# A graph network's middle rounds set half a round apart, with other engines for the head products and another order on ScalarE

## The edit

Sums by head: the two products of messages and weights move from GpSimd to VectorE, behind the one-hots of the same iteration; the copy of the weights into the message rows moves from GpSimd to ScalarE, with a semaphore of its own. GpSimd is left with the index row. Middle: a half works on the first part of one round (up to the gates) and on the second part of the round before, in an order written for each engine; one half runs ahead of the loop and one behind it. Second edge pass: ScalarE scales an iteration's source rows ahead of its one-hots.

```diff
--- before.py
+++ after.py
@@ -1114,8 +1114,8 @@
         rel = [a.sb(f"rel{h}", [P, T]) for h in range(2)]
         onehot = [a.sb(f"onehot{h}", [P, T, P]) for h in range(2)]
         wm = [a.sb(f"wm{h}", [P, T, MSG]) for h in range(2)]
-        (tables, numbered, rel_done, oh_done, wm_done, agg_done, acc_done, sp_passed) = (a.sem(n) for n in (
-            "tables", "numbered", "rel_done", "oh_done", "wm_done", "agg_done", "acc_done", "sp_passed"))
+        (tables, numbered, keys_done, rel_done, oh_done, wm_done, agg_done, acc_done, sp_passed) = (a.sem(n) for n in (
+            "tables", "numbered", "keys_done", "rel_done", "oh_done", "wm_done", "agg_done", "acc_done", "sp_passed"))
         landed = [a.sem(f"landed{h}") for h in range(2)]
         view = by_lane(keyed)
         LAND = 2 * G * 16
@@ -1141,7 +1141,7 @@
                     for h in range(2):
                         j = 2 * i + 2 + h
 
-                        hold(sp, sp_passed, (wm_done, j - 1), (rel_done, j - 1))
+                        hold(sp, sp_passed, (wm_done, j - 1), (keys_done, j - 1))
                         load(j, h)
 
             @block.gpsimd
@@ -1150,23 +1150,22 @@
                 g.iota(number[:, :], pattern=[[1, P]], base=0, channel_multiplier=0,
                        allow_small_or_imprecise_dtypes=True).then_inc(numbered, 1)
 
-                def weigh(j, h, i):
-                    pool.wait_ge(landed[h], LAND * (i + 1))
+            @block.scalar
+            def _(act):
+                s = nc.scalar
+                s.preload_act_table_set(TABLES)
+
+                def keys(j, h, i):
+                    act.wait_ge(landed[h], LAND * (i + 1))
                     if not isinstance(j, int):
-                        pool.wait_ge(agg_done, G * (j - 1))
-                    p_ = kd[h][:, :, 0:HEADS]
-                    for lo, hi in ((0, S), (S, FEAT)):
-                        n = (hi - lo) // HEADS
-                        g.tensor_tensor(wm[h][:, :, lo:hi].rearrange("p u (n c) -> p u n c", n=HEADS),
-                                        msg[h][:, :, lo:hi].rearrange("p u (n c) -> p u n c", n=HEADS),
-                                        bc(p_, 3, n), ALU.mult)
-                    g.tensor_copy(wm[h][:, :, FEAT:MSG], p_).then_inc(wm_done, 1)
-
-                weigh(0, 0, 0)
-                weigh(1, 1, 0)
-                with pool.Fori(1, QUAD_ITERS // 2) as i:
+                        act.wait_ge(agg_done, G * (j - 1))
+                    s.activation(wm[h][:, :, FEAT:MSG], kd[h][:, :, 0:HEADS], ACT.Copy).then_inc(keys_done, 1)
+
+                keys(0, 0, 0)
+                keys(1, 1, 0)
+                with act.Fori(1, QUAD_ITERS // 2) as i:
                     for h in range(2):
-                        weigh(2 * i + h, h, i)
+                        keys(2 * i + h, h, i)
 
             @block.tensor
             def _(pe):
@@ -1175,6 +1174,7 @@
                 def aggregate(j, h):
                     pe.wait_ge(oh_done, j + 1)
                     pe.wait_ge(wm_done, j + 1)
+                    pe.wait_ge(keys_done, j + 1)
                     if not isinstance(j, int):
                         pe.wait_ge(acc_done, G * (j - 1) + 1)
                     for n in range(G):
@@ -1203,6 +1203,11 @@
                     dve.wait_ge(rel_done, j + 1)
                     v.tensor_tensor(onehot[h][:, :, :], bc(number[:, :], 1, T), bc(rel[h][:, :], 2, P), ALU.is_equal)\
                         .then_inc(oh_done, 1)
+                    for lo, hi in ((0, S), (S, FEAT)):
+                        last = v.tensor_tensor(wm[h][:, :, lo:hi].rearrange("p u (n c) -> p u n c", n=HEADS),
+                                               msg[h][:, :, lo:hi].rearrange("p u (n c) -> p u n c", n=HEADS),
+                                               bc(kd[h][:, :, 0:HEADS], 3, (hi - lo) // HEADS), ALU.mult)
+                    last.then_inc(wm_done, 1)
 
                 def accumulate(j, h):
                     _, bs = nc.values_load_multi_w_load_instructions(
@@ -1274,7 +1279,7 @@
             for g in range(0, NB, per):
                 yield 4 * h + g // per, g, min(per, NB - g)
 
-        PER = 20
+        PER, FIRST = 20, 10
 
         with nc.Block() as block:
             @block.gpsimd
@@ -1323,17 +1328,19 @@
                     hold(sp, sp_passed, (sem[h]["h_done"], i + 2))
                     sp.dma_start(tr[2 * i + h], eb[h][:, :, :]).then_inc(sem[h]["stored_h"], 16)
 
-                with sp.Fori(0, TURNS - 1) as i:
-                    for h in range(2):
+                def half(i, h, more):
+                    if more:
                         load(i, h)
-                    for h in range(2):
-                        store_x(i, h)
-                    for h in range(2):
-                        store_h(i, h)
-                for h in range(2):
-                    store_x(TURNS - 1, h)
-                for h in range(2):
-                    store_h(TURNS - 1, h)
+                    store_x(i, h)
+                    store_h(i, h)
+
+                half(0, 0, True)
+                with sp.Fori(0, TURNS - 2) as i:
+                    half(i, 1, True)
+                    half(i + 1, 0, True)
+                half(TURNS - 2, 1, True)
+                half(TURNS - 1, 0, False)
+                half(TURNS - 1, 1, False)
                 for h in range(2):
                     sp.wait_ge(sem[h]["stored_x"], 16 * (TURNS + 1))
                     sp.wait_ge(sem[h]["stored_h"], 16 * (TURNS + 1))
@@ -1418,35 +1425,38 @@
                     dve.sem_inc(sem[h]["h_done"], 1)
                     divide(0, h, Chain(dve, sem[h]["chain"]))
 
-                def round_pair(i, more):
-                    c = [Chain(dve, sem[h]["chain"], i, PER) for h in range(2)]
-                    for h in range(2):
-                        c[h].n = 2
-                    for h in range(2):
-                        first_sum(i, h, c[h])
-                    for h in range(2):
-                        first_norm(i, h, c[h])
-                    for h in range(2):
-                        wide(i, h, c[h], LOW, "mapped_low").then_inc(sem[h]["ff_low"], 1)
-                    for h in range(2):
-                        wide_end(i, h, c[h])
-                    for h in range(2):
-                        gate(i, h, c[h])
-                    for h in range(2):
-                        second_sum(i, h, c[h])
-                    for h in range(2):
-                        second_norm(i, h, c[h])
-                    if more:
-                        for h in range(2):
-                            divide(i + 1, h, c[h])
-                    for h in range(2):
-                        conv_rows(i, h, c[h])
-                    for h in range(2):
-                        assert c[h].n == (PER + 2 if more else PER), c[h].n
-
-                with dve.Fori(0, TURNS - 1) as i:
-                    round_pair(i, True)
-                round_pair(TURNS - 1, False)
+                def half(i, x, j, y, more=True):
+
+                    cx, cy = (Chain(dve, sem[h]["chain"], 0 if k is None else k, PER) for h, k in ((x, i), (y, j)))
+                    cx.n, cy.n = 2, FIRST
+                    if i is not None:
+                        first_sum(i, x, cx)
+                        first_norm(i, x, cx)
+                    if j is not None:
+                        second_sum(j, y, cy)
+                    if i is not None:
+                        wide(i, x, cx, LOW, "mapped_low").then_inc(sem[x]["ff_low"], 1)
+                    if j is not None:
+                        second_norm(j, y, cy)
+                    if i is not None:
+                        wide_end(i, x, cx)
+                    if j is not None:
+                        if more:
+                            divide(j + 1, y, cy)
+                        conv_rows(j, y, cy)
+                        assert cy.n == (PER + 2 if more else PER), cy.n
+                    if i is not None:
+                        gate(i, x, cx)
+                        assert cx.n == FIRST, cx.n
+
+                half(0, 0, None, 1)
+                half(0, 1, 0, 0)
+                with dve.Fori(1, TURNS - 1) as i:
+                    half(i, 0, i - 1, 1)
+                    half(i, 1, i, 0)
+                half(TURNS - 1, 0, TURNS - 2, 1)
+                half(TURNS - 1, 1, TURNS - 1, 0, more=False)
+                half(None, 0, TURNS - 1, 1, more=False)
 
             @block.scalar
             def _(act):
@@ -1490,26 +1500,32 @@
                     inverse_root(s, c, stat[h][:, 0, :], log[h][:, 0, :]).then_inc(sem[h]["rooted2"], 1)
 
                 act.wait_ge(weights, 16 * W)
-                with act.Fori(0, TURNS) as i:
-                    c = [Chain(act, sem[h]["achain"], i, 4) for h in range(2)]
-                    for h in range(2):
-                        copy_out(i, h, "turned1", "out1")
-                    for h in range(2):
-                        root(i, h, c[h])
```

(90 more changed lines are left out.)

## The computation

```python
# attention: a is one weight per edge and head (8 heads)
a = jnp.exp(a - amax[edge_dst])
# sums by head: weighted messages per destination node
ns = jax.ops.segment_sum(vs * a[..., None], edge_dst, num_segments=n)
nv = jax.ops.segment_sum(vv * a[..., None, None], edge_dst, num_segments=n)
# middle: everything per node
ps, pv = _eq_lin(ns, nv, proj_ws, proj_bs, proj_wv)
x = node_input + _merge(ps, pv)
s2, v2 = _eq_ln(x, ln2_w0, ln2_b0, ln2_w1)
fs, fv = _eq_lin(s2, v2, f1_ws, f1_bs, f1_wv)          # wide maps, then gates
os_, ov = _eq_lin(silu(fs[:, :M0]), fv * sigmoid(fs[:, M0:]), f2_ws, f2_bs, f2_wv)
x = _layernorm(node_input + x + _merge(os_, ov))
h_s, h_v = s @ lin1_ws, einsum('nci,cd->ndi', v, lin1_wv)
# second edge pass
w = silu(edge_scalars @ fc_w1) @ fc_w2                  # five parts w1..w5
m = [w1 * es * e0, w4 * (ev . e1), w2 * es * e1, w3 * ev * e0, w5 * cross(ev, e1)]
agg = jax.ops.segment_sum(m, edge_dst, num_segments=n)
```

## Baseline

| | before |
|---|---|
| median of three runs | 13119.99 us (13105.91 to 13147.1) |
| the profiled execution | 13163.14 us, span 13161.3 us |
| granted TensorE clock, mean | 0.836 of full speed |
| PE, DVE, ACT, POOL busy | 69%, 62%, 46%, 48% |
| sums by head | about 6755 to 7805 us of the span |
| middle | about 7805 to 8690 us |
| second edge pass | about 8690 to 12950 us |

### One profiled run, no edit

The page is one execution under the profiler, slowest core; times in us unless marked ns, Lnnn a source line. Parts: engine busy times, 40 slices in busy tenths (PEclk is TensorE's granted clock), DMA queues, the critical chain, the costliest instruction groups (busy, mean ns, idle before and its releaser), DMA issues. The chain is left out here.

```text
span 13161.3 us, 200234 instructions
## 1 busy us (share of the span) xinstructions
PE 9060.5 (69%) x51550; PEld 7234.8 (55%) x51550; DVE 8173.8 (62%) x20461; ACT 6032.6 (46%) x14698; POOL 6341.3 (48%) x5659
## 2 busy tenths in 40 slices
PE   5666666666666666666537766667777777777766
PEld 3455444455455445545436765556666666666656
DVE  4556555555656555555578775556666666666654
ACT  2555555555545555555400002246555555555542
POOL 1555555555555555555438860034444444444430
PEclk7888888888888888888768876678888988988888
DMA  3222222222222222222335541134444444444443
GB/s 90 75 78 78 76 77 76 78 76 76 77 76 80 77 77 77 78 74 78 86 107 173 174 123 34 33 90 134 128 131 130 132 130 130 132 132 130 130 121 103
DMA packets 1025157, 1301.85 MB, mean 99 GB/s; under 512 B 356442, under 2 KB 662016, under 8 KB 1024516
## 3 DMA queue, kind: packets, MB, share of 16 engines
q1 hardware_dynamic: 773636, 838.93, 20.1%
q0 software_dynamic: 251136, 459.61, 13.8%
HBM read 830.83 MB, written 467.10 MB: 99 GB/s over the span
## 5 line engine op out<-in xcount | busy, mean ns | idle before, releaser
L1689 POOL DMA_INDIRECT conv_src<-conv_table,conv_pair x1872 | 1954.9, 1044 | 2097.5 <-DVE conv_prod L1852 1581.6
L669 POOL DMA_INDIRECT att_srcg<-src_table,att_rec x1680 | 1732.9, 1032 | 2198.4 <-DMA att_rec<-in_att_rec 1028.2
L1780 ACT ACTIVATE conv_scaled<-conv_onehot,conv_pair 128x128 f32<-128x128 f32 x5592 | 1659.2, 387 | 1532.7 <-issue 759.4
L728 PE MATMUL att_banks<-att_ident,att_ch 128*128 128x128 f32 (+1 forms) x5004 | 781.2, 293 | 1831.3 <-ACT att_chT L817 1523.8
L669 POOL DMA_INDIRECT att_dstg<-dst_table,att_rec x1680 | 1741.2, 1036 | 564.1 <-issue 559.8
L728 PEld LDWEIGHTS att_banks<-att_ident,att_ch 128*128 128x128 f32 (+1 forms) x5004 | 584.2, 144 | 2063.5 <-ACT att_chT L817 1614.5
L1862 DVE SCALAR_TENSOR_TENSOR conv_acc<-conv_acc,conv_keep,conv_banks 128x320 f32<-128x320 f32 x1856 | 907.2, 509 | 776.6 <-PE conv_banks L1744 575.4
L1722 PE MATMUL conv_banks<-conv_w_last,conv_hid 64*128 64x224 f32 x1858 | 674.0, 446 | 869.0 <-DVE conv_prod L1852 854.0
L935 DVE TENSOR_TENSOR att_ch<-att_wS,att_m 128x512 f32<-128x512 f32 x418 | 288.9, 691 | 1578.5 <-ACT att_wS L809 1191.6
L1735 PE MATMUL conv_banks<-conv_prod,conv_onehot 128*128 128x192 f32 x3712 | 1129.4, 390 | 0.0
L741 PE MATMUL att_banks<-att_w_b,att_chT 128*128 128x224 f32 x3328 | 1054.7, 400 | 0.9 <-issue 0.9
(11 more groups left out here) (339 smaller groups left out, 22941.0 us busy)
## 6 DMA issues: line engine op xcount, KB each, us to landing
agg<-conv_acc SPq DMA_DIRECT2D x928, 288.0 KB
attend_msg<-messages SPq DMA_DIRECT2D x520, 320.0 KB, 3.0
messages<-att_msg SPq DMA_DIRECT2D x416, 320.0 KB
conv_pair<-in_conv_rec SPq DMA_DIRECT2D x944, 70.0 KB
att_es<-in_att_es SPq DMA_DIRECT2D x212, 256.0 KB
conv_src<-conv_table,conv_pair POOLq DMA_INDIRECT x1872
out_row<-agg SPq DMA_DIRECT2D x14, 2016.0 KB, 10.0
att_srcg<-src_table,att_rec POOLq DMA_INDIRECT x1680
```

The lines of the kernel that those rows point to most:

```text
L669: g.indirect_dma_start(out=rows[slot][:, u, :], out_offset=None, in_=table[:, :], in_offset=bass.IndirectOffsetOnAxis(ap=rec[q][:, UNIT * ...
L728: last = t.transpose(banks[0:hi - lo, BT + c % 2, u * P:u * P + P], ch[h][:, u, lo:hi], ident[:, :])
L1689: g.indirect_dma_start(out=src[q][:, u, 0, :], out_offset=None, in_=x_table[:, :], in_offset=bass.IndirectOffsetOnAxis(ap=ends[q][:, u // ...
L1780: last = s.activation(scaled[h][:, u, d, :], onehot[h][:, u, :], ACT.Copy, scale=geo[q][:, u // 2, u % 2, PLANE_AT[d]:PLANE_AT[d] + 1])
```

## On the chip

The kernel now needs 1.0% more time.

| | before | after |
|---|---|---|
| median | 13146.88 us (13086.03 to 13179.61, 10 runs) | 13270.75 us (13231.05 to 13311.93, 10 runs) |
| ratio, 95% interval | | 1.010 [1.0081, 1.0119] |
| span of the profiled execution | 13161.3 us | 13276.2 us |
| first edge pass (not edited) | 6218 us | 6328 us |
| sums by head | 1033 us | 949 us |

The forecast was 12,970 us; the change made the kernel 1.0% slower. The forecast took 150 us off the 13,120 us of three runs; the ten runs of the kernel before beside this result have their median at 13,147 us. A stage's length here runs from the start of TensorE's first instruction for it to the start of the last. The four differences, 110 - 84 + 58 + 31, are 115 us, which is the whole difference of the spans (114.9 us). The three edited stages together give 5 us; the rest lies in a stage ahead of them that has the same instructions in both programs.

The account below looks back on a forecast made before the run. Each stage had its own limit: VectorE in the sums, the chain through transposes, copies and maps in the middle, waits for TensorE in the second pass. 100 + 45 + 5 = 150 us less gave 12,970 us, range 12,860 to 13,070.

Parts of the forecast that it names:

- 100 + 45 + 5: Whole kernel: us saved in the sums by head, the middle and the second edge pass, together 150 us less.
- the middle's term, 53 us a half: Middle: offset halves take 53 us against 59 us a round; fourteen rounds save about 85 us, 45 us net.
- 7.3 us of VectorE in place of 8.07 us of GpSimd: Sums by head: VectorE then sets the iteration's pace; 130 iterations times 0.75 us give 100 us less.
- The assumption behind it: Sums by head: VectorE's one-hots of 2048 elements fall from 4.03 to 2.4 us once GpSimd falls silent.
- The other term, 40 us for filling and draining: Middle: the extra half gives 40 us back from about 85 us saved, leaving 45 us less.
- 5 us at most: Second edge pass: VectorE's products wait mostly for TensorE, so scaling sources earlier saves at most 5 us over the pass.
- The rival that was named: Sums by head: late loads or contended products make iterations 9.4 us, adding 170 us; about 13,200 us; slower overall given 0.05.

## Looking back

### Why the prediction was wrong

**The main cause.** The kernel became 1.0% slower, and of the 115 us between the two profiled executions 110 lie in the first edge pass (6218 to 6328 us), whose instructions are the same, in the same order, in both programs. The forecast's sum, 100 + 45 + 5, had a term for each edited stage and put the effect on the others at nothing, without a reason; that step failed, and it is the largest. What grew in the first pass is waiting: TensorE's busy time there is 4125 and 4123 us.

The second step that failed is the middle's term, 53 us a half, priced at a clock that the new order was not granted: 58 us more instead of 45 less. Each part of the change was also tried alone, on one other chip. With the sums by head edited alone the kernel was 0.8% slower although their own stage fell by 84 us: the profile has 69 us more in the first pass, 62 in the second and 21 in the middle. With the middle alone it was 0.9% slower, with 61 us more in the middle itself, 24 in the first pass and 40 in the second. With ScalarE's order in the second pass alone it was 0.8% faster. The three add up to 0.83% slower, within the interval of the whole change (0.81 to 1.19%).

So it is the edit to the sums that brings most of the loss in the first pass. In all eleven profiles the gather on GpSimd takes 957 to 959 ns in the median where the sums are the old ones and 946 to 949 ns where they are the new ones, although the gathers' own code is the same. On the two faster chips the first pass took 5970 to 6004 us in five kernels with the old sums, and 6043 and 6128 us in the two with the new ones. What in the edit does it is not settled. Two candidates were tried, and neither brought the pass back: with idle instructions behind the sums, which brought the fetches of the second pass back (87 packets in 1000 us, 88 in the kernel before), the first pass took 6128 us, and with an elementwise product and a copy kept in GpSimd's program it was still 79 us over the kernel before (6297 us, on a chip of nearly equal speed). How a gather that is 11 ns shorter goes with a longer pass was only seen, not explained. The size of the loss in this pass is uncertain as well: each stage length is from one execution, whole runs of one kernel spread by about 0.5% to either side, and idle instructions put behind the edited sums came with 85 us more in the pass ahead of them, behind the old sums with 30.

**Sums by head: right.** An iteration was to need 7.3 us of VectorE in place of 8.07 us of GpSimd, 100 us less over 130 iterations. Measured: 949 us over 130 iterations are 7.30 us. The gain was 84 us, since the stage before averaged 7.95 us (1033 us) and the 8.07 us came from 250 us in its middle. The assumption behind it held too: one-hots of 2048 elements took 4.03 us beside GpSimd's products and 2.29 us without them. Not every instruction of VectorE's gained: an accumulation takes 328 ns, and took 327. What makes the one-hots slow beside GpSimd's products was not shown.

**Middle: wrong, 45 us less forecast, 58 us more measured.** The forecast charged 53 us for a half, with TensorE's 41 us of work a round taken from the lockstep order, at its granted clock of 0.63 to 0.68. The instructions were right and the clock was not. The middle as a whole, before and after (the column behind POOL's is the granted clock; POOL is idle here):

```profile
7831.00:8654.00 823.00, 571.48 (x2645) 440.80 (x2646) 432.59 (x623) 189.06 (x350) 0.00 (x0) 0.66 0.10 29
```

```profile
7859.00:8740.00 881.00, 713.50 (x2645) 545.73 (x2643) 433.19 (x622) 189.32 (x350) 0.00 (x0) 0.56 0.09 27
```

The same matmuls kept TensorE busy for 714 us instead of 571, 51 us a round instead of 41. TensorE's waits in the lockstep order, some of which are long:

```profile
8092.70 0.45 PE L1522 MATMUL mid_banks<-mid_ident,mid_xn 128*96 128x128 f32 x1 [8.43 <-DVE mid_xn L265]
...
8163.86 0.45 PE L1522 MATMUL mid_banks<-mid_ident,mid_out 128*96 128x128 f32 x1 [19.18 <-DVE mid_out L1403]
```

and in the offset order, where five short ones of 1.3 to 2.5 us stand in each half (the idle time stands in the bracket):

```profile
8184.63 1.00 PE L1556 MATMUL mid_banks<-mid_f_s,mid_sT 64*128 64x192 f32 x2 [2.46 <-ACT mid_vT L1475]
8194.11 1.00 PE L1556 MATMUL mid_banks<-mid_f_s,mid_sT 64*128 64x192 f32 x2 [1.92 <-DVE mid_ff L1383]
8204.69 0.69 PE L1547 MATMUL mid_banks<-mid_l_s,mid_sT 64*128 64x64 f32 x2 [1.92 <-ACT mid_vT L1477]
8216.08 0.42 PE L1538 MATMUL mid_banks<-mid_ident,mid_xn 128*96 128x128 f32 x1 [1.94 <-DVE mid_eb L1416]
```

In the lockstep order TensorE ran from 8092.7 to 8119.7 us without a gap. Within this run the clock rose to the upper level, 1.00 of full speed, and fell to 0.50 again; after two short waits (5.58 and 1.37 us) and more matmuls it was back at the upper level, for 13.7 us:

```profile
8092.70:8098.30 5.60, 5.60 (x27) 4.99 (x28) 1.24 (x2) 2.34 (x4) 0.00 (x0) 0.50 0.00 0
8098.30:8105.10 6.80, 6.80 (x28) 3.90 (x27) 1.82 (x2) 2.40 (x5) 0.00 (x0) 1.00 0.00 0
8105.10:8132.40 27.30, 20.35 (x58) 12.73 (x58) 12.82 (x12) 9.60 (x10) 0.00 (x0) 0.50 0.00 0
8132.40:8146.10 13.70, 11.76 (x102) 11.15 (x100) 5.90 (x8) 3.86 (x9) 0.00 (x0) 1.00 0.00 0
```

In the offset order, in the two halves from 8101 to 8224 us, it was at 0.50 of full speed for 58.0 of each 61.4 us, though busy for 48.4 of the 58.0; the first of the two:

```profile
8101.30:8159.30 58.00, 48.44 (x171) 37.13 (x171) 31.23 (x45) 11.86 (x22) 0.00 (x0) 0.50 0.10 32
8159.30:8162.70 3.40, 3.40 (x20) 2.60 (x18) 0.00 (x0) 1.67 (x4) 0.00 (x0) 1.00 0.00 0
```

Elsewhere in the middle the upper level came more often, so that the middle has 0.56 on average. The eleven halves after the first two took 57.5 to 61.8 us, 60.1 in the mean, and not 53: over 14 halves that is 99 of the 103 us between the forecast and the measurement. The other term, 40 us for filling and draining, had no row behind it, but fits what is left: 881 us are 14 times 60.1 and 40 more. That the clock is the cause, and not the order, was shown by adding work: 44 idle transposes a half in those short waits raised the granted clock from 0.56 to 0.73 and shortened the stage from 879 to 772 us, 46 us under the lockstep order on a chip of the same speed. So the mechanism of the offset holds where the clock is held up. That the 46 us nearly equal the forecast's 45 is chance: the forecast reckoned with neither the 44 transposes nor a clock of 0.73. Why the clock is granted less in the new order was not shown beyond the rows above. They show two levels, 0.50 and 1.00, and 48.4 us of work in 58.0 us at the lower one throughout.

**Second edge pass: wrong in size.** The forecast gave the earlier scaling of the sources 5 us at most, by the waits that the profile puts down to them. Alone it made the pass 97 us shorter (3909 to 3812 us) and the kernel 0.8% faster. VectorE's idle time accounts for it: it fell by 19 us ahead of the products that read the sources, which had been ready only 1.38 us (median) before their first use, and by 79 us where VectorE adds up what TensorE's aggregating matmuls leave. The forecast looked at the first wait alone; what makes the second one shorter is not shown. In the whole change the pass was 31 us longer, not shorter, since the other two edits lengthen it, though neither touches it: with the sums edited alone it took 62 us more, with the middle edited alone 40 us more. There too VectorE is busy for 2769 to 2775 us, and waits longer for those matmuls (775 and 730 us instead of 671). The parts alone add up to 62 + 40 - 97 = 5 us, so 26 us of the 31 stay unexplained, on another chip and from one execution each. The place of the loop's code is a part of the 62 us: idle instructions ahead of it, which change nothing else, raised the instruction fetches from about 12 to 17 a turn and the pass by 26 us. It is no part of the 31 us: in the whole change the loop made 78 fetches in 1000 us, not 127 as with the sums edited alone. Nor does the number of fetches order the times (81 packets in 1000 us beside a pass of 3967 us, 88 beside 3909 us).

**The range and the rival.** The rival that was named, at about 13,200 us (its own terms, 13,120 + 170 - 50, give 13,240), had late loads or slow products in the sums. It did not come: VectorE waited there almost only for its own results (21.8 of 28 us idle in 250), at 190 GB/s. The range reached up to 13,070 us, since it covered only how the edited stages might come out and left even the named rival outside; the loss came from the clock and from stages that nobody had edited. That 13,271 us lies near the rival's figure is chance.

### What to carry to other kernels

Price TensorE's work at either level of its clock (0.50 and 1.00 here), not at the mean that the old order was granted: an order that cuts long runs and long waits into short ones can be busier and slower (here 714 us of work in a stage of 881 us, against 571 us in 823). Time each part of a change alone, and compare the unedited stages too; here one part's gain of 84 us was lost in stages that it doesn't touch, and another part was worth 97 us that the whole didn't show. A table of direct waits doesn't price another order: here it gave 5 us for what was worth 97, most of it in a wait for another engine. Look at how early an input is ready, too.

### What was not expected of the hardware

- Work for nothing made a stage faster: 44 transposes more per half, 107 us less for the stage, with a granted clock of 0.73 instead of 0.56.
- Code that is the same ran differently in another program: the gather's median on GpSimd was 957 ns or 946 ns, and the first pass took 69 to 154 us more in the programs with the shorter gather. Between the kernel before and the kernel after the difference was waiting alone.
- The number of instruction fetches of a loop depends on where it lies: 87 or 88 packets in 1000 us in one place, 127 and 130 in another.
- Chips differ by more than the change: the kernel before took 13146.88, 12779.11, 12785.24 and 13152.91 us beside the four groups of runs.
